# Expert weights kept in SBUF per layer, rows that carry their gate and destination, state products on VectorE

### What is the reference?

```python
h = _layernorm(x) * (1 + ca) + sa
x = x + ga * attention(h)            # layer 0: RWKV-4 scan; layer 1: RWKV-6
h = _layernorm(x) * (1 + cb) + sb
x = x + gb * experts(h)

# layer 0's experts (layer 1: silu, no biases)
topw, topi = top_k(softmax(h @ Wr + br), 2); topw = topw / sum(topw)
for e in range(8):
    out += gates[:, e:e+1] * (gelu(h @ W1[e] + b1[e]) @ W2[e] + b2[e])

# layer 1's attention, per head of 8 channels and per token
kv = k_t[..., :, None] * v_t[..., None, :]
y = einsum('bhk,bhkj->bhj', r_t, S + u * kv)
S = d_t[..., None] * S + kv
```

### What was edited?

- Each layer's eight experts (both matrices) are loaded once into `bank`. A group's first 8 blocks belong to experts 0 to 7 and take both matrices from there. Of the later blocks (15 or 7 per group) only the first matrix is loaded, into a ring of three; the second is taken from `bank` by a register that TensorE loads (`chosen`).
- A row is 130 wide instead of 128: it carries its destination (token and choice) and its gate. Unused slots carry a destination out of bounds. ScalarE's copy of a block's rows multiplies by the gate, and GpSimd sends each block's rows by indirect DMA to their tokens (`sends`); one or two plain DMAs per group read them back in the order of the tokens. The sum over two rows is by the identity.
- Layer 0's second bias is added per block by a product with 8 rows on TensorE; the gates turned per expert and the diagonal are gone.
- The products of K and spread V are on VectorE, in place, and so is the product with R; the V buffer is free once TensorE has summed it.
- The `ORDER` strings of all engines are new, and layer 1's experts are loaded after layer 0's last block.

```diff
+NDMAX = NQMAX - NE
+D0 = [Q0[g] - NE * g for g in range(NG + 1)]
...
-WR, XG, HID, YR, VS = 5, 3, 2, 6, 4
+WR, XG, HID, YR, VS = 3, 4, 2, 6, 4
+RW, DEST, WEIGHT = P + 2, P, P + 1
+NOWHERE = 1 << 20
...
-    xg_rows = [nc.dram_tensor(f"xg_rows{g}", (NQ[g] * P, P), F32, kind="Internal").ap() for g in range(NG)]
-    y_rows = [nc.dram_tensor(f"y_rows{g}", (NQ[g] * P, P), F32, kind="Internal").ap() for g in range(NG)]
+    xg_rows = [nc.dram_tensor(f"xg_rows{g}", (NQ[g] * P, RW), F32, kind="Internal").ap() for g in range(NG)]
+    y_rows = [nc.dram_tensor(f"y_rows{g}", (GT[g] * TOPK * P, P), F32, kind="Internal").ap() for g in range(NG)]
...
-        w_ring = sb("w_ring", [P, WR, 2 * FH])
-        xg = sb("xg", [P, XG, UNIT, P])
+        bank = sb("bank", [P, NE, 2 * FH])
+        w_ring = sb("w_ring", [P, WR, FH])
+        xg = sb("xg", [P, XG, UNIT, RW])
...
-        htok = sb("htok", [P, NT, P])
-        yt = sb("yt", [P, TOPK, NT, P])
-        dg = sb("dg", [P, TOPK, NT, P])
+        htok = sb("htok", [P, NT, TOPK, RW])
...
-                sp.dma_start(xg_rows[g].rearrange("(p r) n -> p (r n)", p=P), zeros[:, 0:NQ[g] * P]).then_inc(s_zeroed, 16)
+                sp.dma_start(xg_rows[g].rearrange("(p r) n -> p (r n)", p=P), zeros[:, 0:NQ[g] * RW]).then_inc(s_zeroed, 16)
+            for e in range(NE):
+                sp.dma_start(bank[:, e, :], wp_d[e]).then_inc(s_bank[e // 2], 16)
...
+            def second_layer():
+                for e in range(NE):
+                    yield
+                    if e == 0:
+                        sp.wait_ge(s_p2, Q0[NB])
+                        for k in range(BPB):
+                            sp.wait_ge(s_got[NB - 1][k], 16)
+                    sp.dma_start(bank[:, e, :], wp_d[NE + e]).then_inc(s_bank[e // 2], 16)
+
             def weights():
                 for g in range(NG):
-                    for q in range(NQ[g]):
-                        n = Q0[g] + q
+                    F = GROUPS[g][0]
+                    for q in range(NE, NQ[g]):
+                        d = D0[g] + q - NE
                         yield
-                        if q == 0:
+                        if q == NE:
                             sp.wait_ge(s_expert, g + 1)
-                        if n >= WR:
-                            sp.wait_ge(s_p2, n - WR + 1)
-                        e = sp.value_load(expert[0:1, g, q:q + 1], min_val=0, max_val=2 * NE - 1)
-                        sp.dma_start(w_ring[:, n % WR, :], wp_d[bass.ds(e, 1)].rearrange("o p n -> p (o n)")).then_inc(s_w[n % WR], 16)
+                        if d >= WR:
+                            sp.wait_ge(s_p1, later_block(d - WR) + 1)
+                        e = sp.value_load(expert[0:1, g, q - NE:q - NE + 1], min_val=0, max_val=NE - 1)
+                        sp.dma_start(w_ring[:, d % WR, :],
+                                     wp_d[NE * F:NE * (F + 1), :, 0:FH][bass.ds(e, 1)].rearrange("o p n -> p (o n)")).then_inc(s_w[d % WR], 16)
             def slots():
                 for g in range(NG):
...
                         if m >= XG:
                             gone = m - XG
                             og = max(k for k in range(NG) if U0[k] <= gone)
-                            sp.wait_ge(s_xt, Q0[og] + in_unit(og, gone - U0[og])[-1] + 1)
+                            for oq in in_unit(og, gone - U0[og]):
+                                n = Q0[og] + oq
+                                sp.wait_ge(s_sent[n % YR], 16 * (n // YR + 1))
                         sp.dma_start(xg[:, m % XG, 0:len(qs), :],
                                      xg_rows[g][qs[0] * P:(qs[-1] + 1) * P, :].rearrange("(q p) n -> p q n", p=P)).then_inc(s_xg[m % XG], 16)
             def rows():
                 for g in range(NG):
-                    for q in range(NQ[g]):
-                        n = Q0[g] + q
+                    of_tokens = y_rows[g].rearrange("(t k p) n -> p t k n", p=P, k=TOPK)
+                    for k in range(GT[g] // TPB):
+                        part = slice(TPB * k, TPB * (k + 1))
                         yield
-                        sp.wait_ge(s_ys, n + 1)
-                        sp.dma_start(y_rows[g][q * P:(q + 1) * P, :], ys[:, n % YR, :]).then_inc(s_yst[n % YR], 16)
+                        if k == 0:
+                            for p in range(YR):
+                                sp.wait_ge(s_sent[p], 16 * ((Q0[g + 1] - 1 - p) // YR + 1))
+                        sp.dma_start(yt[g][:, part], of_tokens[:, part]).then_inc(s_got[g][k], 16)
...
-                                                    htok[:, t, :], None, bounds_check=NQ[g] * P - 1,
+                                                    htok[:, t, k, :], None, bounds_check=NQ[g] * P - 1,
...
-            def gets():
+            def sends():
                 for g in range(NG):
-                    for t in range(GT[g]):
-                        for k in range(TOPK):
-                            yield
-                            if t == 0 and k == 0:
-                                for p in range(YR):
-                                    pool.wait_ge(s_yst[p], 16 * ((Q0[g + 1] - 1 - p) // YR + 1))
-                                if g:
-                                    pool.wait_ge(s_fin, B0[g])
-                            pool.indirect_dma_start(yt[:, k, t, :], None, y_rows[g],
-                                                    bass.IndirectOffsetOnAxis(row_of[:, g, k, t:t + 1], 0)).then_inc(s_got[t // TPB], 16)
-
-            def products():
-
-                for b in range(NB):
-                    A = A1[b]
-                    for part in spans(b):
-                        at0, width = part[0] * BLK, len(part) * BLK
-                        for j in range(HK):
-                            m = loads_before(b, step(b, part[0], j))
-                            yield
-                            pool.wait_ge(*read_count(b, job("k"), part[-1]))
-                            pool.wait_ge(s_vs[m % VS], 16 * (m // VS + 1))
-                            pool.tensor_tensor(vs[m % VS][:, 0:width], A["K"][:, at0:at0 + width], vs[m % VS][:, 0:width],
-                                               ALU.mult).then_inc(s_kv[b], 1)
-
-            merged(ORDER.get("POOL", ""), p=puts(), g=gets(), k=products())
+                    for q in range(NQ[g]):
+                        n = Q0[g] + q
+                        m = U0[g] + q // UNIT
+                        yield
+                        pool.wait_ge(s_ys, n + 1)
+                        dest = xg[:, m % XG, q % UNIT, DEST:DEST + 1].bitcast(I32)
+                        pool.indirect_dma_start(y_rows[g], bass.IndirectOffsetOnAxis(dest, 0), ys[:, n % YR, :], None,
+                                                bounds_check=GT[g] * TOPK * P - 1, oob_is_err=False).then_inc(s_sent[n % YR], 16)
+
+            merged(ORDER.get("POOL", ""), p=puts(), g=sends())
...
-                    act.activation(htok[:, TPB * k:TPB * (k + 1), :].rearrange("p t n -> p (t n)"), rest, ACT.Copy).then_inc(s_htok, 1)
+                    act.activation(htok[:, TPB * k:TPB * (k + 1), :, 0:P],
+                                   rest.rearrange("p (t n) -> p t n", n=P).unsqueeze(2).broadcast_to([P, TPB, TOPK, P]),
+                                   ACT.Copy).then_inc(s_htok, 1)
...
-                if F == 0:
-                    for k in range(nt // TPB):
-                        yield
-                        act.wait_ge(s_gps, BPB * g + k + 1)
-                        act.activation(blk(gT[g], k), rest[0:NE, :], ACT.Copy).then_inc(s_gT, 1)
...
-                for n in range(Q0[NG]):
-                    yield
-                    act.wait_ge(s_p2, n + 1)
-                    if n >= YR:
-                        act.wait_ge(s_yst[n % YR], 16 * (n // YR))
-                    act.activation(ys[:, n % YR, :], second_bank(n), ACT.Copy).then_inc(s_ys, 1)
+                for g in range(NG):
+                    for q in range(NQ[g]):
+                        n = Q0[g] + q
+                        m = U0[g] + q // UNIT
+                        yield
+                        act.wait_ge(s_p2, n + 1)
+                        if n >= YR:
+                            act.wait_ge(s_sent[n % YR], 16 * (n // YR))
+                        act.activation(ys[:, n % YR, :], second_bank(n), ACT.Copy,
+                                       scale=xg[:, m % XG, q % UNIT, WEIGHT:WEIGHT + 1]).then_inc(s_ys, 1)
...
-                if F == 0:
-                    for k in range(nt // TPB):
-                        yield
-                        if k == 0:
-                            pe.wait_ge(s_spot, g + 1)
-                            pe.wait_ge(s_G, g + 1)
-                        else:
-                            pe.wait_ge(s_gT, BPB * g + k)
-                        for n in range(TPB):
-                            last = pe.matmul(rest[0:NE, n * P:(n + 1) * P], gmat[:, g, TPB * k + n, :], ident[:], start=True, stop=True)
```

(184 more changed lines are left out.)

67 lines of the change are left out of this document (21 added, 46 removed), and 26 rows, old and new, of the table ORDER.

### What did one profiled run look like?

How to read it: one execution, slowest core, us unless ns; L and a number is a source line. 1 busy time by engine, 2 the same in 40 slices (tenths; PEclk the granted TensorE clock), 3 DMA queues, 4 the chain that set the end, 5 groups by cost and what they waited for, 6 DMA issues and landing times.

```text
span 644.2 us, 8035 instructions
## 1 busy us (share of the span) xinstructions
PE 468.5 (73%) x2601; PEld 358.5 (56%) x2601; DVE 273.1 (42%) x545; ACT 210.2 (33%) x491; POOL 179.8 (28%) x166
## 2 busy tenths in 40 slices
PE   6964625997355699989675888687898976479662
PEld 4631514997354585548243652245786866478662
DVE  1589883203000026369935468688664331001010
ACT  3276301574232244554110224212333332133320
POOL 2000065006307100143770007624204036401313
PEclk9976757799587799989895878689899898598985
DMA  8800042497484443657210006438766574397631
GB/s 300 314 1 0 0 185 68 127 312 222 134 237 132 143 130 111 175 136 215 55 50 8 0 2 232 143 102 233 212 205 181 182 208 147 96 280 227 185 112 45
DMA packets 54072, 94.15 MB, mean 146 GB/s; under 512 B 7336, under 2 KB 33552, under 8 KB 53648
## 3 DMA queue, kind: packets, MB, share of 16 engines
q1 hardware_dynamic: 49936, 85.26, 43.0%
q0 software_dynamic: 4096, 8.40, 4.1%
HBM read 74.36 MB, written 19.27 MB: 145 GB/s over the span
## 4 chain that ended last, share of the span: by engine, by line
PE 52%; DVE 21%; another core or an unknown queue 11%; DMA 6%; issue 4%; ACT 3%; SPq 1%; POOL 1%; POOLq 0%; DVEq 0%; ACTq 0%
PE PP L899 12%; PE PP L886 11%; PE PP L966 6%; DVE arena L1350 5%; PE PP L770 3%; PE PP L762 3%; DVE arena L1359 3%; PE PP L927 2%; PE PP L754 2%; DMA xg<-xg_rows 2%; PE PP L987 2%; DMA w_ring<-experts_dram 2%; PE PP L866 2%; PE PP L786 2%
## 5 line engine op out<-in xcount | busy, mean ns | idle before, releaser
L899 PE MATMUL PP<-w_ring,hid 128*128 128x128 f32 x792 | 113.8, 295 | 52.7 <-ACT hid L640 26.7
L899 PEld LDWEIGHTS PP<-w_ring,hid 128*128 128x128 f32 x792 | 104.0, 205 | 67.3 <-issue 64.6
L491 POOL DMA_INDIRECT xg_rows<-htok,row_of x64 | 70.4, 1100 | 205.3 <-DVE row_of L1250 187.3
L886 PE MATMUL PP<-xs,w_ring 128*128 128x128 f32 x792 | 108.9, 291 | 2.4 <-issue 1.6
L886 PEld LDWEIGHTS PP<-xs,w_ring 128*128 128x128 f32 x792 | 103.4, 207 | 10.3 <-issue 9.1
L506 POOL DMA_INDIRECT yt<-y_rows,row_of x64 | 65.7, 1027 | 122.8 <-DMA y_rows<-ys 103.9
L1287 DVE SCALAR_TENSOR_TENSOR x<-PP,gate,x 128x512 f32<-128x512 f32 x8 | 6.0, 750 | 174.9 <-PE PP L927 166.6
L520 POOL TENSOR_TENSOR arena<-arena 128x512 f32<-128x512 f32 (+1 forms) x24 | 39.9, 1676 | 126.6 <-DMA arena<-v_rows 123.0
L640 ACT ACTIVATE hid<-PP,b1q 128x128 f32<-128x128 f32 x184 | 51.2, 376 | 38.3 <-PE PP L886 20.5
L652 ACT ACTIVATE ys<-PP 128x128 f32<-128x128 f32 x99 | 28.0, 284 | 89.5 <-PE PP L899 71.6
L644 ACT ACTIVATE hid<-PP 128x512 f32<-128x512 f32 x53 | 31.7, 598 | 67.3 <-PE PP L886 43.9
(11 more groups left out here) (173 smaller groups left out, 590.6 us busy)
## 6 DMA issues: line engine op xcount, KB each, us to landing
w_ring<-experts_dram SPq DMA_DIRECT2D x99, 512.0 KB
y_rows<-ys SPq DMA_DIRECT2D x99, 64.0 KB
xg<-xg_rows SPq DMA_DIRECT2D x21, 256.0 KB
xg_rows<-arena SPq DMA_DIRECT2D x3, 1472.0 KB, 9.4
arena<-v_rows SPq DMA_DIRECT2D x8, 512.0 KB
arena<-v_rows SPq DMA_DIRECT2D x16, 256.0 KB
xg_rows<-arena SPq DMA_DIRECT2D x2, 960.0 KB, 14.5
x<-x_t_dram SPq DMA_DIRECT2D x4, 256.0 KB, 5.0
```

The lines of the kernel that those rows point to most:

```text
L491: pool.indirect_dma_start(xg_rows[g], bass.IndirectOffsetOnAxis(row_of[:, g, k, t:t + 1], 0), htok[:, t, :], None, bounds_check=NQ[g] * P - 1,
L886: last = pe.matmul(PP[:, n % 2, c * P:(c + 1) * P], w_ring[:, n % WR, c * P:(c + 1) * P], xs[:, m % 2, o:o + P], start=True, stop=True)
L899: last = pe.matmul(second_bank(n), hid[:, n % HID, c * P:(c + 1) * P], w_ring[:, n % WR, FH + c * P:FH + (c + 1) * P], start=(c == 0), sto ...
```

### How fast was the old version?

| | us |
|---|---|
| median of 3 runs | 573.96 (573.77 to 575.26) |
| span of the profiled execution | 644.2 |
| TensorE busy / weight load | 468.5 / 358.5 |
| VectorE busy | 273.1 |
| ScalarE busy | 210.2 |
| GpSimd busy | 179.8 |

### What did the forecast say?

It took a chain of waits, 52% TensorE, 21% VectorE, 17% unnamed queues and DMA, as the bound. -85 + 12 + 13 + 5 = -55 us of trace, -49 by the clock: 525; 10 more: 515 us, between 478 and 556.

### Did it help?

The edit saved 3.0% of the run time.

The changed kernel takes 556.15 us (552.86 to 559.21, 4 runs) against 573.99 us: a ratio of 0.970, 95% interval 0.9645 to 0.9748, or 18 us. The forecast was 515 us with 556 as its upper bound. The direction was right; the gain is a third of the 59 us foretold.

What follows compares the result with a forecast made beforehand.

Steps and rivals of the forecast that it cites:

- The waits: Chain's 11% on unnamed queues and 6% on DMA, about 110 us of trace; about 85 expected to go.
- The load of 5.57 us: A weight load in the expert stretch, on which the chain was said to stand.
- stretch from 135 to 195 us: Expert stretch: TensorE busy 38 of 60 us at DMA share 0.70, the chain said to stand on weight loads.
- Shrinking every term by 574/644: Whole kernel: trace span 644 us against 574 us by the clock, so trace terms were shrunk by 0.89.
- Weights: Expert weight loads: 99 of 512 KB become 16 of 512 KB and 59 of 256 KB, less than half the bytes.
- Gathers: 64 gathers, 65.7 us of GpSimd in five bursts after each group's last stored row; plain reads replace each burst.
- State products: K by V products enter VectorE's chain: some 20 us added, 8 returned by faster scans, net 12.
- The 8 us that the scans were to give back: Scans on VectorE: 3.98 us beside GpSimd, 2.31 without it, so 8 us return.
- Bias: 46 bias products, two passes each at 295 ns, add up to 27 us to TensorE, half hidden: 13 us.
- Register reads: Reading the block numbers on TensorE, for which no row existed: 5 us allowed.
- Earlier blocks pull the second batch forward: Earlier block ends were to pull the second batch forward, a gain of 10 us more.
- The rival: 99 scatters at 1.03 us starve the six row buffers, TensorE stalls at each block: about 595 us; slower given 0.09.

### Why was the forecast right in direction and wrong in size?

The main cause of the measured 18 us: TensorE's work sets the time of both kernels, and the change lets it stand idle less. By a second trace of before, taken because the first spanned 70 us more than the timed runs, TensorE is busy 450.6 of 570.5 us before and 461.0 of 557.4 us after: idle time falls from 119.9 to 96.4 us, 23.5 us, and 10.4 us of added work is paid out of that, which leaves the 13.1 us between the two spans. Of the 23.5 us, 16 lie between 200 and 400 us, where layer 1's attention makes TensorE wait for VectorE (32.5 us of such waits before, 8.9 after), and 10 after 400 us; the start loses 3. Which part of the change did the 16 is open, as told at the end. So the direction came out right, but hardly by the path that was summed: with half of the weights' bytes, plain reads in place of gathers and the state products on VectorE, together, the kernel before took 565.7 us, 8 us less (3 to 13).

**The waits were sized on the wrong execution.** The forecast took 17% of a 644 us chain, some 110 us on DMA and unnamed queues, for waits that loads and gathers cause, and let 85 of them go. This is the step that failed. The timed runs took 574 us, and a second profile of the same kernel spans 570.5 us, names no unknown queue and shows 5% on DMA, 29 us. The missing 70 us were mostly just those waits. Nor were they waits on weights in the first trace itself. There ScalarE stood 56 us behind a releaser without a name ("remote"; none in the second trace), at instructions that the program lets wait for TensorE, VectorE and stored rows and not for weights; what held it stays open. TensorE's waits put down to weight loads add up to 0.8 us in the first trace and 0.3 in the second. The load of 5.57 us that the forecast took from the chain, and that ended ahead of its stretch from 135 to 195 us, left TensorE idle for 0.44 us. In the first trace (us, times, longest; then TensorE's timeline behind that load):

```profile
ACT hid L640 <- remote: 17.5, 4, 7.3
ACT ys L652 <- remote: 17.3, 5, 4.7
ACT hid L644 <- remote: 17.2, 4, 8.5
...
PE PP L886 <- DMA w_ring<-experts_dram: 0.8, 2, 0.4
```

```profile
133.04 1.16 PE L886 MATMUL PP<-xs,w_ring 128*128 128x128 f32 x8 [0.44 <-DMA w_ring<-experts_dram]
```

All of TensorE's waits that end with a DMA are 24.3 us in the second trace of before and 12.3 after the change: some 12 us were there to be won, not 85. Shrinking every term by 574/644 treated the excess as evenly spread, when most of it sat in the very term that carried the sum. In the stretch from 135 to 195 us TensorE was busy 50.9 us in the second trace of before and 50.3 after the change: there was nothing to win there.

**Weights.** Of 51 MB, taking 25 MB away from the kernel before gave 2 us, within the measurement's uncertainty. From 135 to 195 us the DMA engines moved 285 GB/s while TensorE was busy 50.9 of 60 us.

**Gathers.** Their 65.7 us on GpSimd were 6 us of time (3 to 9): with plain reads in their place TensorE's only wait on them, at the end of the last group, fell from 14.1 to 7.0 us. Earlier bursts ran while TensorE worked on another group's blocks.

**State products.** Put at a net cost of 12 us. The 8 us that the scans were to give back came (46.5 to 38.4 us for all of them). Moved alone in the kernel before, the products cost 4 us. In the changed kernel, putting them back on GpSimd, one between two sends, costs 13 us, give or take 4: long scans then take 3.76 us on average instead of 2.29. So there, with this placing, the move is a gain, because GpSimd has the sends to issue and does not run ahead. The forecast saw both prices, 2.31 and 3.98 us, but not that the sends change which one is paid. The Trainium skill, "SBUF — State Buffer", section "SBUF: two separate sides", says that VectorE with two SBUF inputs and GpSimd reading SBUF lock each other out for whole instructions. The trace agrees: with the products back on GpSimd, a scan that began at 259.20 us beside a product running from 259.01 to 261.02 ended at 263.18, 2.16 us behind the product's end, and a scan alone takes 2.29.

**Bias.** 13 us were allowed, after hiding half of 27. Leaving the products out of the changed kernel saves 15 us, so the size was about right. But the old form's price was not taken off: leaving the bias out of the kernel before saves 10. The net is 5 us, give or take 8.

**Register reads.** 5 us were allowed without a row. They cost 15, give or take 5: with fixed places instead of the 59 reads the kernel took 541.3 us. The trace shows 15 reads in a row as a stall of 8.29 us. The Trainium skill, "DMA: Bandwidth & Descriptors", section "Latency and other measured facts", gives a register load a floor of about 600 ns. The trace differs, and the measurement decides: the load itself shows 301 ns, and a read with its companions holds TensorE for 0.55 us (8.29 over 15).

**Earlier blocks pull the second batch forward.** 10 us were counted for it. At first they did: VectorE took up the first layer's last sum 13.3 us earlier (305.6 against 318.9 us). By the second batch's first scan it was lost (385.0 against 382.5). Without the register reads that scan comes at 368.7 us, after a sum at 299.1: from the sum to the scan it is 10 us less than with them.

**The rival**, that 99 sends in order starve the row buffers and stall TensorE, did not happen: GpSimd waited 191.5 us for rows, and ScalarE, which fills them, for no send.

**What stays open.** Half weights, plain reads and products on VectorE together, with the old order of the streams, gave 8 us (3 to 13). The change gave 18 in spite of 5 for the bias and 15 for the reads. So, if these effects add up, some 30 us (18 - 8 + 5 + 15, give or take 10) belong to the rest, for which the forecast had no term: the new order of all engines' streams, the gates moved from a diagonal to ScalarE's copy, sends in place of stored rows, and the layer's experts loaded at once. The windows bear on this: from 200 to 400 us the three parts leave TensorE's idle time at 33.9 us, like before (34.3); the changed kernel has 17.9, and 26.2 with its products back on GpSimd. It keeps more expert blocks for that stretch: in the first 100 us of it 158 instructions of the second product, where the kernel before and the one with the three parts, both with the old order, have 120. This speaks for the order, but does not show it: the 30 us are what other measurements leave over, the old streams and the new have different parts, and the new order on the old kernel was not tried.

### What carries over to other kernels?

Before sizing waits from a trace, set its span beside the timed median; if they differ, find where the excess sits before pricing anything; here it sat mostly in waits without a name, and those could not be priced from that trace. The length of a load on a chain is not a wait: ask for how long the busy engine stood idle for it (here 0.44 of 5.57 us). Where one engine is busy 80% of an undisturbed run, price a change by what it adds to and takes off that engine, old form included (the bias products, by their row 22 us of TensorE, were worth 15), and count other engines' time only where that engine has nothing else to run. Registers read in a row on the busiest engine are work on it: spread them, or read them while it waits anyway.

### What did the runs show of the hardware?

Behind a long stall TensorE ran at the lower of its two clock levels. In the changed kernel, TensorE's timeline around its second stall behind register reads:

```profile
359.71 1.98 PE L995 MATMUL PP<-arena,tdw 64*128 64x512 f32 x4
361.62 1.98 PE L995 MATMUL PP<-arena,maaw 32*128 32x512 f32 x4
370.27 3.75 PE L995 MATMUL PP<-arena,wproj 128*128 128x512 f32 x4 [6.67 <-issue]
373.96 3.78 PE L995 MATMUL PP<-arena,maaw2g 32*128 32x512 f32 x4
```

```profile
370.00:380.00 10.00, 9.70 (x11) 0.50 0.45 125
```

Four instructions of 32x512 took 1.98 us before the stall of 6.67 us and 3.78 us behind it. From 360 to 365 us the granted clock is 0.98; in the window from 370 to 380 us it is 0.50, the lower level (1.2 GHz). Without the register reads, where TensorE waits at most 0.87 us in this place, the four groups of instructions from the first one behind the stall take 11.4 us instead of 13.5.

The stalls were paid in two ways. Without the 59 reads TensorE's idle time is 9.9 us less (86.5 instead of 96.4) and its busy time 9.5 us less (451.5 instead of 461.0) for the same 2629 instructions, at a mean granted clock of 0.894 instead of 0.876. But not every slow stretch stands behind a stall: from 350 to 355 us, ahead of this one, TensorE was busy all the time at a clock of 0.50.
